# A fused layer on one core: attention scores in plain fp32 from four 32-row tiles, instead of a split in three passes with block-diagonal queries

## The diff under test

Scores of a chunk become eight plain fp32 matmuls of 32 rows of keys (two heads) by 256 columns of queries. The query tile `qm` holds the queries twice, once with the odd heads' rows set to zero and once with the even ones' (ScalarE scales by a column `parity`). Row group g writes bank S(g), in the order g = 0 to 3 for one half of the heads, then for the other. The high and low copies of keys and queries and the small transfers go. Banks have fixed purposes: S0 to S3 for scores, projections, and one result, G0 and G1 for transposes, keys with values and results. The state is accumulated in PSUM, and VectorE only masks it out. The residual goes to a buffer `xr` of its own, loads of x start a block earlier, plain transfers move from GpSimd's to SyncE's queue, and the normalisation at the end of a block is one pass of ScalarE instead of two. The first transposes, loads and constants are set up in one block instead of two. VectorE still masks three of four score banks, ScalarE with GpSimd the fourth.

```diff
-USES = (["kv0", "s00", "s01", "s02", "s03", "kv1", "s10", ...
+CYCLE = {"G0": ("kv1", "xT0", "kv2", "kv3", "x3T0", "lgu", "lgt"), "G1": ("xT1", "y0", "y1", "x3T1", "y3"),
+         "S0": ("s0", "s1", "q0", "s2", "s3", "kv0"), "S1": ("s0", "s1", "q1", "s2", "s3", "y2"),
+         "S2": ("s0", "s1", "s2", "k0", "s3"), "S3": ("s0", "s1", "s2", "k1", "s3")}
...
             def scores(t, b, s):
-                pe.wait_ge(qd_in[t % 2], 16 * HH * (2 * b + t // 2 + 1))
+                pe.wait_ge(qm_ready, b + 1)
                 pos = slice(t * CH, (t + 1) * CH)
                 for g in range(4):
-                    bank = take(f"s{t}{g}", b)
-                    k, hs = g // 2, slice(4 * (g % 2), 4 * (g % 2) + 4)
-                    last = three(nc, ps_w[bank][:], kh[s][:, k, pos], kl[s][:, k, pos],
-                                 qd[t % 2][:, 0, k, hs, :], qd[t % 2][:, 1, k, hs, :], True, True)
-                    last.then_inc(full[bank], 1)
+                    take(f"S{g}", f"s{t}", b)
+                for k in range(KD):
+                    for g in range(4):
+                        rows = slice(32 * g, 32 * g + 32)
+                        last = nc.tensor.matmul(bank[f"S{g}"][:, 2 * k * CH:(2 * k + 2) * CH], kt[s][rows, k, pos],
+                                                qm[s][rows, k, :, pos], start=True, stop=True, skip_group_check=True)
+                        if k == KD - 1:
+                            last.then_inc(full[f"S{g}"], 1)
...
+            def queries(s, b):          # ScalarE
+                emptied(act, "S0", "q0", b)
+                emptied(act, "S1", "q1", b)
+                for e in range(2):
+                    last = nc.scalar.activation(qm[s][:, :, e, :], qt[s][:], ACT.Copy, scale=c["parity"][:, e:e + 1])
+                last.then_inc(qm_ready, 1)
...
-                    mask = c["head_mask"][:].unsqueeze(1).to_broadcast([P, KD, P])
-                    if i == 0:
-                        nc.vector.tensor_tensor(state[0][:], ps_st[:], mask, ALU.mult).then_inc(st_added, 1)
-                    else:
-                        ch.link(nc.vector.tensor_tensor(fresh[:], ps_st[:], mask, ALU.mult))
-                        nc.vector.tensor_tensor(state[i % 2][:], fresh[:], state[(i - 1) % 2][:],
-                                                ALU.add).then_inc(st_added, 1)
+                    nc.vector.tensor_tensor(state[i % 2][:], ps_st[:],
+                                            c["head_mask"][:].unsqueeze(1).to_broadcast([P, KD, P]),
+                                            ALU.mult).then_inc(st_ready, 1)
...
             with pe.Fori(0, B) as r:
                 for s in range(RPB):
                     b = RPB * r + s
-                    pe.wait_ge(kl_ready, b + 1)
-                    keys_values(0, b, s)
                     scores(0, b, s)
-                    keys_values(1, b, s)
+                    keys_values(1, s, "G0", b)
+                    pe.wait_ge(xn_ready, b + 2)
+                    for k in (1, 0):
+                        turn(xn, k, f"G{k}", f"xT{k}", b)
                     scores(1, b, s)
                     outputs(0, b, s, r)
+                    for k in range(KD):
+                        emptied(pe, f"G{k}", f"xT{k}", b)
+                    for k in range(KD):
+                        project("q", k, 1 - s, f"S{k}", b)
...
                     scores(3, b, s)
                     outputs(2, b, s, r)
-                    turn_rows3(b + 1)
-                    result(2, b)
+                    turn_rows3(b)
+                    result(2, "S1", b)
                     outputs(3, b, s, r)
-                    logits_up(b + 1)
-                    result(3, b)
-                    logits_turned(b + 1)
+                    keys_values(0, 1 - s, "S0", b)
+                    logits_up(b)
+                    result(3, "G1", b)
+                    logits_turned(b)
```

More of the change, by code:

```diff
@@ L884, in attention, with round_of, fills, filled @@
         NC_ROW = S // CH
[L886 to L924, removed]
+        def round_of(n, b):
+            if b is None:
+                return PROLOGUE[n]
+            return EPILOGUE[n] if isinstance(b, int) else CYCLE[n]
+        def fills(n, use, b):
+            before = 0 if b is None else len(PROLOGUE[n]) + len(CYCLE[n]) * b
+            return before + round_of(n, b).index(use)
+        def filled(eng, n, use, b):
+            eng.wait_ge(full[n], fills(n, use, b) + 1)
+        def emptied(eng, n, use, b):
+            eng.wait_ge(free[n], fills(n, use, b) + 1)
         block = ctx.enter_context(nc.Block())
@@ L929, in _ @@
         def _(sp):
+            sp.dma_start(xb[0][:], xv[0]).then_inc(x_in[0], 16)
+            sp.dma_start(xb[1][:], xv[1]).then_inc(x_in[1], 16)
+            with nc.allow_non_contiguous_dma(reason="two columns of biases"):
+                sp.dma_start(bq_c[:], bq.rearrange("(k p) -> p k", p=P)).then_inc(b_in, 16)
+                sp.dma_start(bk_c[:], bk.rearrange("(k p) -> p k", p=P)).then_inc(b_in, 16)
+            sp.dma_start(bkv_r[:, 1], bv.unsqueeze(0).to_broadcast([P, D])).then_inc(b_in, 16)
+            sp.dma_start(bo_r[:], bo.unsqueeze(0).to_broadcast([P, D])).then_inc(b_in, 16)
+            sp.wait_ge(blank, 1)
+            sp.dma_start(ov[NB], x2[1][:]).then_inc(x2_out[1], 16)
+            sp.wait_ge(xr_ready, 1)
+            sp.wait_ge(xn_ready, 1)
+            sp.dma_start(xb[0][:], xv[2]).then_inc(x_in[0], 16)
             with sp.Fori(0, B) as r:
@@ L932, in _ @@
                     b = RPB * r + s
[L933 to L944, removed]
+                    sp.wait_ge(xr_ready, b + 2)
@@ new lines, in _ @@
+                    sp.wait_ge(xn_ready, b + 2)
+                    sp.dma_start(xb[1 - s][:], xv[b + 3]).then_inc(x_in[1 - s], 16)
+                    sp.wait_ge(xn3_ready, b + 1)
+                    sp.dma_start(tv[b], xn3[:]).then_inc(xn3_out, 16)
+                    emptied(sp, "G1", "y3", b)
+                    sp.dma_start(ov[b], x2[s][:]).then_inc(x2_out[s], 16)
+            sp.wait_ge(xn3_ready, NB + 1)
+            sp.dma_start(tv[NB], xn3[:]).then_inc(xn3_out, 16)
+            sp.wait_ge(xn3_out, 16 * (NB + 1))
@@ L946, in _, with residual @@
+            for s in range(2):
+                sp.wait_ge(x2_out[s], 16 * (B + s))
+                sp.wait_ge(x_in[s], 16 * (B + 2 - s))
         @block.gpsimd
         def _(pool):
-            def residual(s, n):
-                pool.wait_ge(xn_ready, n)
-                nc.gpsimd.tensor_tensor(xb[s][:], xb[s][:], bo_r[:].unsqueeze(1).to_broadcast([P, TPB, D]),
+            def residual(s, n_in):
+                pool.wait_ge(x_in[s], n_in)
+                step_past(pool, c["passed"])
+                nc.gpsimd.tensor_tensor(xr[s][:], xb[s][:], bo_r[:].unsqueeze(1).to_broadcast([P, TPB, D]),
@@ L966, in low_keys @@
[L966 to L974, removed]
+                for g in (3,):
+                    emptied(pool, f"S{g}", f"s{t}", b)
+                    step_past(pool, c["passed"])
+                    nc.gpsimd.tensor_tensor(ss[t % 2][:, g], ss[t % 2][:, g],
+                                            c["causal"][:].unsqueeze(1).to_broadcast([P, 4, CH]),
+                                            ALU.mult).then_inc(masked, 1)
@@ new lines, in values @@
+            def values(t, n, b):
+                p = t % 2
+                emptied(pool, n, f"kv{t}", b)
+                step_past(pool, c["passed"])
+                v4 = kv[p][:, 1].rearrange("p (g e d) -> p g e d", e=2, d=HD)
+                x4 = vx[p][:].rearrange("p (g e) d -> p g e d", e=2)
+                nc.gpsimd.tensor_copy(x4[:, :, 0, 0:HD], v4[:, :, 0, :])
+                nc.gpsimd.tensor_copy(x4[:, :, 1, HD:], v4[:, :, 1, :]).then_inc(vx_ready, 1)
+            nc.gpsimd.memset(x2[1][:], 1.0).then_inc(blank, 1)
@@ L977, in _ @@
                     b = RPB * r + s
[L978 to L998, removed]
+                    masked_scores(0, b)
+                    values(1, "G0", b)
+                    pool.wait_ge(free["G1"], fills("G1", "xT1", b))
+                    residual(1 - s, 16 * (r + 1 + s))
+                    masked_scores(1, b)
+                    values(2, "G0", b)
+                    masked_scores(2, b)
+                    values(3, "G0", b)
+                    masked_scores(3, b)
+                    values(0, "S0", b)
         @block.scalar
@@ L1004, in root @@
                 nc.scalar.activation(sd[:], sd[:], ACT.Sqrt).then_inc(ready, 1)
[L1006 to L1014, removed]
-                                         bias=bk_c[:, k:k + 1]).then_inc(free[bank], 1)
-                    if k == 0:
-                        act.wait_ge(free[q_bank], q_n)
-                        nc.scalar.copy(q2[s][:, 0], qt[s][:]).then_inc(qh_ready, 1)
-                act.wait_ge(free[banks[1][0]], banks[1][1])
-                nc.scalar.copy(kh[s][:], kt[s][:]).then_inc(kh_ready, 1)
@@ L1022, in scores, with turned @@
```

(194 more changed lines are left out.)

190 lines of the change are left out of this document (90 added, 100 removed).

## The computation

```python
x = x + 0.5 * ffn(layernorm(x))
# attention, 16 heads of 16, h = layernorm(x)
q, k, v = h @ Wq.T + bq, h @ Wk.T + bk, h @ Wv.T + bv      # (B, H, L, 16)
scores = einsum('bhqd,bhkd->bhqk', q, k) * tril(ones) * gamma[h] ** q_index
x = x + (einsum('bhqk,bhkd->bhqd', scores, v)) @ Wo.T + bo  # no softmax
x = x + 0.5 * ffn(layernorm(x))
```

## Baseline

| | |
|---|---|
| median of three runs | 2501.56 us (2500.56 to 2501.57) |
| profiled execution, its span | 2500.2 us |
| TensorE busy | 2204.4 us (88%) |
| VectorE busy | 1572.0 us (63%) |
| ScalarE busy | 796.8 us (32%) |
| GpSimd busy | 1262.3 us (50%) |

### One profiled run, no edit

The page is one execution under the profiler, slowest core; times in us unless marked ns, Lnnn a source line. Parts: engine busy times, 40 slices in busy tenths (PEclk is TensorE's granted clock), DMA queues, the critical chain, the costliest instruction groups (busy, mean ns, idle before and its releaser), DMA issues. The chain is left out here.

```text
span 2500.2 us, 42766 instructions
## 1 busy us (share of the span) xinstructions
PE 2204.4 (88%) x15549; PEld 1902.0 (76%) x15549; DVE 1572.0 (63%) x3191; ACT 796.8 (32%) x1516; POOL 1262.3 (50%) x1183
## 2 busy tenths in 40 slices
PE   4248999999999994899999999725999999999997
PEld 3127999999999993777777777514999999999996
DVE  7884656656656654667767766695555555555554
ACT  3222323323323322333333333322233233233232
POOL 4565666666666664333433333364444444544444
PEclk8558999999999996999999999856999999999998
DMA  4462323323323322222322322321233233233333
GB/s 135 54 191 52 79 44 79 80 45 79 79 45 80 78 44 53 68 64 65 81 70 61 79 72 61 94 2 60 41 78 77 48 78 76 49 78 76 48 78 42
DMA packets 154529, 172.73 MB, mean 69 GB/s; under 512 B 40928, under 2 KB 134368, under 8 KB 154336
## 3 DMA queue, kind: packets, MB, share of 16 engines
q0 software_dynamic: 61760, 97.21, 20.9%
q1 hardware_dynamic: 92736, 75.10, 11.6%
HBM read 103.73 MB, written 62.20 MB: 66 GB/s over the span
## 5 line engine op out<-in xcount | busy, mean ns | idle before, releaser
L709 DVE CAST f_gh<-f_gelu 128x512 fp32r<-128x512 f32 x514 | 242.4, 472 | 614.3 <-ACT f_gelu L668 610.1
L668 ACT ACTIVATE f_gelu<-f_ps_up 128x512 f32<-128x512 f32 x514 | 307.7, 599 | 974.2 <-PE f_ps_up L71 974.2
L69 PE MATMUL f_ps_out<-f_wdh,f_gh 128*128 128x256 f32 x2048 | 576.1, 281 | 0.2 <-DVE f_gl L64 0.2
L71 PE MATMUL f_ps_out<-f_wdl,f_gh 128*128 128x256 f32 x2048 | 574.2, 280 | 0.0
L70 PE MATMUL f_ps_out<-f_wdh,f_gl 128*128 128x256 f32 x2048 | 572.7, 280 | 0.0
L69 PE MATMUL f_ps_up<-f_xh,f_wgh 128*128 128x512 f32 x1028 | 414.2, 403 | 5.7 <-DVE f_xl L64 5.7
L71 PE MATMUL f_ps_up<-f_xl,f_wgh 128*128 128x512 f32 x1028 | 408.3, 397 | 0.0
L70 PE MATMUL f_ps_up<-f_xh,f_wgl 128*128 128x512 f32 x1028 | 407.6, 396 | 0.0
L69 PEld LDWEIGHTS f_ps_out<-f_wdh,f_gh 128*128 128x128 f32 x2048 | 384.6, 188 | 28.7 <-DVE f_gl L64 6.5
L70 PEld LDWEIGHTS f_ps_out<-f_wdh,f_gl 128*128 128x128 f32 x2048 | 385.1, 188 | 23.3
L71 PEld LDWEIGHTS f_ps_out<-f_wdl,f_gh 128*128 128x128 f32 x2048 | 385.9, 188 | 0.0
(11 more groups left out here) (235 smaller groups left out, 3667.5 us busy)
## 6 DMA issues: line engine op xcount, KB each, us to landing
f_wg_raw<-in_w_gate SPq DMA_DIRECT2D x18, 1024.0 KB, 4.9
f_wd_raw<-in_w_down SPq DMA_DIRECT2D x18, 1024.0 KB, 8.6
a_qd<-a_q SPq DMA_DIRECT2D x512, 32.0 KB, 2.0
a_xb<-after_moe POOLq DMA_DIRECT2D x18, 512.0 KB, 4.6
out_rows<-a_x POOLq DMA_DIRECT2D x17, 512.0 KB, 5.1
dispatch_rows<-a_xn POOLq DMA_DIRECT2D x17, 512.0 KB, 3.8
r_x<-in_x SPq DMA_DIRECT2D x8, 1024.0 KB, 6.9
f_xg<-in_x,f_idx_row POOLq DMA_INDIRECT x136, 2.8
```

Of the source, the lines that this page charges most:

```text
L69: nc.tensor.matmul(out, ah, bh, start=first, stop=False)
L71: return nc.tensor.matmul(out, ah, bl, start=False, stop=final)
L668: nc.scalar.activation(g[s][:], ps_up[s][:], ACT.Gelu).then_inc(g_ready, 1)
L709: nc.vector.tensor_copy(gh[s][:], g[s][:]).then_inc(gh_ready, 1)
```

## A guess before measuring

The prediction took TensorE to set the attention's pace, with VectorE close behind. Sixteen blocks, each 5.6 us shorter, make 90 us and the simpler start some 4 us: 2502 - 94 = 2408 us, range 2380 to 2440 us.

## Timing with the edit

Change in run time: -3.8%.

The changed kernel takes 2406.78 us (median of four, 2404.95 to 2407.28), the kernel before in the same job 2501.06 us: a ratio of 0.962, 95% interval 0.961 to 0.964. The forecast of 2408 us holds.

What follows compares the result with a forecast made beforehand.

Steps and rivals of the forecast that it cites:

- If row tiles overlap as these column tiles do: Score matmuls on TensorE: overlapping row tiles would cost 1.0 us per chunk; 1.2 us taken, against 2.8 us before.
- the case named for a slower kernel: Score row tiles run one after another: 4.3 us per chunk against 2.8, about 2590 us; chance of slower 0.05.
- 1 us more waiting per block than now: Attention block: TensorE's waits for VectorE were put at 1 us more per block than in the kernel before.
- The places: TensorE was to wait for VectorE where projections need emptied banks and before the result of the third chunk.
- VectorE close behind TensorE: Attention block, new order: VectorE busy some 24 us per block with its waits still to come, block about 31 us.
- 5.6 us less: Attention block: from about 36.6 us to about 31 us, 5.6 us less; sixteen blocks make 90 us.
- some 4 us: Start of the attention: the simpler start was to give some 4 us.

## Review

### Why the prediction was right

**The main cause.** TensorE set the length of an attention block. The change took 7.0 us per block of score matmuls from it, and gave the engines an order and banks in which most of that time comes back: TensorE's other work grew by some 0.8 us per block and its waits by 1.1 us, and a block fell from 37.0 to 31.9 us, 82 us in sixteen blocks. The start and end of the attention gave 12 us. Both halves are needed, as runs with one half alone show (one execution each):

| | scores at the old price on TensorE | scores at the low price |
|---|---|---|
| old order and banks | 37.0 us per block, 2501 us | 35.9 us, 2482 us (one fp32r pass of three) |
| new order and banks | 35.9 us, 2476 us (twelve stand-in matmuls) | 31.9 us, 2407 us (the change) |

Either half alone is worth 1.1 us per block, both together 5.1 us. The low price in the old order has one more cost in its 35.9 us: of these four kernels, only there the granted clock fell to half within the loop, for some 3.4 us once in most blocks. Its blocks at a clock of 1.00 took 35.2 us, which makes that half worth 1.8 us; the two halves then come to 2.9 us, still far from 5.1. At the old price TensorE has little to gain from order: it idled 1.5 us per block before, and 0.6 us with the new order at that price. At the low price the old order leaves it idle 5.6 us per block at a clock of 1.00, and the new one 2.6 us.

**"If row tiles overlap as these column tiles do": 1.2 us per chunk against 2.8.** Right, and a little better: 1.07 against 2.83 us. The forecast took it from matmuls of 32 columns that were already in the kernel. With all eight matmuls on the same 32 rows a chunk took 3.65 us at a granted clock of 1.00, so overlap of the four row groups makes the price; that run took 2668 us. This was also the case named for a slower kernel, with 4.3 us per chunk and 2590 us: somewhat too dear per chunk, and too cheap in time, since the granted clock of that run's loop fell to a mean of 0.80, for which the forecast had no term. The Trainium skill, page "TensorEngine Tiling (Array Packing)", section "Key Properties", says that different tiles can load weights and multiply in parallel; by that rule, the trace agrees, with a factor of 3.4 of the possible four.

**"1 us more waiting per block than now".** Right in size: TensorE idles 2.6 us per block, against 1.5 us. All the engines named as releasers are VectorE. The Trainium skill, page "TensorEngine Tiling (Array Packing)", section "PSUM Bottleneck", warns that evacuation of PSUM may limit once tiling has made TensorE faster; here the waits for VectorE are mostly for results that it takes out of PSUM, and TensorE waits 1.1 us per block more than before. The places were half right. The wait before the third chunk's result is there (0.62 us), a wait before the projections is not; instead TensorE waits 1.21 us for the bank that VectorE empties behind three masks at the start of a block, and 0.59 us for the logits' copy at its end.

**"VectorE close behind TensorE."** Right as a description (23.0 us busy per block, where the forecast had some 24), not as a second bound. Taking 3.2 us of masks from VectorE in each block made the block 1.1 us shorter (2391.7 us), all of it out of TensorE's waits. Moving the emptying of that bank ahead of two masks gave nothing in time (2407.1 us): 0.86 us of wait went and 0.54 us came back behind the postponed masks; over the loop 0.2 us of waits per block were gained. Here, a wait was shortened by less work in front of it and hardly by another order of the same work.

**"5.6 us less" per block, and "some 4 us" for the simpler start.** Both terms were off and cancelled, so that 2408 us lies within 2 us of the measured 2406.8 us is luck; that it lies in the range is not. The block gave 5.1 us instead of 5.6, 8 us less in all. The forecast had 36.6 us for a block of before, and its own terms, 6.4 us of work less and 1 us more of waiting, give 5.4 us and not 5.6; measured are 37.0 us, and 6.2 and 1.1 us. The start and the end gave 12 us instead of 4. At the start TensorE's first projection begins 3.1 us earlier (986.98 us against 990.08) and the way from there to the first copy of the next router's logits is shorter by another 5.4 us. At the end, the last wait for the normalised rows, which ScalarE now makes in one pass, fell from 5.85 to 4.46 us. That the setup in one block, the missing low halves of keys and the missing small transfers make the start shorter is argued; no run took one of them alone.

**A step the forecast did not have.** It never asked whether the old order could have used cheap scores as well. Mostly it could not: there TensorE waited up to 1.86 us for the low half of the heads' outputs, 1.56 us for a mask in the rotating banks, 1.08 us for the state and 1.00 us for the normalised rows, each made by VectorE. Halving the masks there too took 0.6 us more off a block at a granted clock of 1.00 (35.2 to 34.6 us) and left TensorE idle 5.1 us per block instead of 5.6; that run took 2464.9 us. Which part of the new order frees it most (banks with fixed purposes, the state without an addition, the earlier load of x, fewer steps between queries and scores) no run has separated; that stays open.

### What to carry to other kernels

When matmuls use a quarter of the array's rows, put them on different row groups, one after another; here, with a bank for each group, that made a plain fp32 matmul of 256 columns cost 0.134 us instead of 0.456 us (four banks in both cases; several groups in one bank were not tried). Before counting on such a saving, list who makes each operand that the faster engine needs next and what stands in front of it in that engine's queue: much the same saving was worth 1.1 us per block in one order (1.8 us at an unbroken clock) and 4.0 us in the other. A change of order at the old price, or of price in the old order, would each have looked like a small gain, 1% of the time. Look at the granted clock before a difference is put down to waits.

### What the runs showed of the hardware that was not expected

**The granted clock fell on a fully busy TensorE.** With all score matmuls on one row group TensorE was busy 238.6 of 240 us, and yet the mean granted clock of the stretch was 0.80, between the two levels of 1.2 and 2.4 GHz; with four row groups it was 1.00 at 220.9 us busy. In one chunk, eight matmuls on 32 of the 128 rows from 1308.97 us on, it was 1.00 up to 1311.0 us, 0.62 in the next 2.5 us and 0.50 from there to 1318.4 us. The next chunk of the same kind, from 1322.75 us on, ran 3.65 us at 1.00, and no fall followed up to 1337 us. So such matmuls do not bring a fall each time, and no run separates what does.

**It fell also where TensorE had less to do.** With one pass of scores in the old order, TensorE was busy 205.5 of 240 us and the mean was 0.96. From 1260 to 1430 us each fall began 0.1 to 1.2 us behind the end of a wait of 1.55 us for a mask, but the same waits that ended at 1191.99 and 1227.25 us had no fall behind them. With halved masks that wait was 1.30 us, TensorE was busy 205.0 of 240 us, and the mean was 1.00.

**Small VectorE instructions stretched to the end of a GpSimd one.** In the kernel before, 48 additions to the state have a median of 0.43 us and a maximum of 1.65 us. A long one, on VectorE and beside GpSimd's subtraction of keys:

```profile
1335.54 1.64 DVE L1156 TENSOR_TENSOR a_state<-a_fresh,a_state 128x256 f32<-128x256 f32 x1
...
1334.52 2.38 POOL L969 TENSOR_TENSOR a_kl<-a_kt,a_kh 128x1024 fp32r<-128x1024 f32 x1
```

GpSimd ends at 1336.90, the addition 0.28 us later, and TensorE waited 0.76 us for it, one of 16 such waits of 12.1 us in all. The Trainium skill, page "SBUF — State Buffer", section "SBUF: two separate sides", says that a VectorE instruction with two inputs in SBUF and a GpSimd instruction that reads SBUF lock each other out for a whole instruction; by that rule, the trace agrees. So it does for the instruction on 4 columns in the changed kernel with halved masks: it starts at 1283.89 us and takes 1.10 us, and GpSimd's mask, 1.28 us from 1283.69, ends 0.02 us before it. The changed kernel takes the state from PSUM with one mask of 0.41 us (maximum 0.417 in 56) and has no such addition. No run tested it alone.
